# Four fused layers on eight cores: work moved between VectorE, ScalarE and GpSimd, all orders new, fewer products of zeros in the front

**Profile.** The page is one execution under the profiler, slowest core; times in us unless marked ns, Lnnn a source line. Parts: engine busy times, 40 slices in busy tenths (PEclk is TensorE's granted clock), DMA queues, the critical chain, the costliest instruction groups (busy, mean ns, idle before and its releaser), DMA issues.

```text
span 167.5 us, 3300 instructions; the slowest of 8 cores (166.4 to 167.5 us)
## 1 busy us (share of the span) xinstructions
PE 153.6 (92%) x1165; PEld 136.4 (81%) x1169; DVE 118.3 (71%) x312; ACT 106.6 (64%) x226; POOL 52.9 (32%) x48
## 2 busy tenths in 40 slices
PE   6659999799999999998998999999799899999992
PEld 2226697578998999996997897999689788999992
DVE  1899478585856979799997558858776677733152
ACT  3444467676967946647284785896659539983840
POOL 8022500895460051963825571010110011600000
PEclk9995999999999999999999999999999999999999
DMA  3999999998008505428000000000000000000012
GB/s 94 281 318 296 320 298 301 311 293 241 16 0 196 184 0 156 131 94 244 7 4 0 0 4 0 0 2 4 0 2 0 0 4 0 0 4 0 0 37 92
DMA packets 4815, 16.48 MB, mean 98 GB/s; under 512 B 544, under 2 KB 1184, under 8 KB 4416
## 3 DMA queue, kind: packets, MB, share of 16 engines
q1 hardware_dynamic: 4800, 16.27, 31.9%
HBM read 15.74 MB, written 0.52 MB: 97 GB/s over the span
## 4 chain that ended last, share of the span: by engine, by line
PE 67%; DVE 24%; issue 3%; POOL 2%; DMA 2%; ACT 1%; DVEq 0%
PE bank L1064 19%; PE bank L1030 19%; PE bank L858 6%; PE bank L879 4%; PE bank L861 3%; PE bank L893 3%; PE bank L970 2%; PE bank L843 2%; DVE stats L1797 2%; DVE gat_sco L1989 2%; DVE gat_sco L2004 2%; DVE ssum L2011 2%; PE bank L1201 2%; DMA cols<-in_cols 2%; DVE smax L1998 1%
## 5 line engine op out<-in xcount | busy, mean ns | idle before, releaser
L473 POOL TENSOR_TENSOR w_lo_ff<-w_ring,w_hi_ff 128x1024 fp32r<-128x1024 f32 x10 | 24.2, 2434 | 15.5 <-ACT w_hi_ff L571 13.3
L480 POOL TENSOR_TENSOR rstd<-var_eps,half_neg 128x2 f32<-128x2 f32 x12 | 9.0, 752 | 55.3 <-DVE var_eps L1630 29.3
L625 ACT ACTIVATE g_hi<-bank,cols 128x256 fp32r<-128x256 f32 x44 | 18.4, 479 | 11.4 <-PE bank L1030 11.4
L1064 PE MATMUL bank<-w_hi_ff,g_hi 128*128 128x256 f32 x80 | 21.2, 292 | 0.0
L1064 PE MATMUL bank<-w_lo_ff,g_hi 128*128 128x256 f32 x80 | 20.4, 283 | 0.0
L1838 DVE TENSOR_TENSOR g_lo<-bank,g_hi 128x512 fp32r<-128x512 f32 x22 | 14.9, 687 | 4.6 <-ACT bank L633 4.5
L633 ACT ACTIVATE bank<-bank,cols 128x256 f32<-128x256 f32 x44 | 17.9, 461 | 0.0
L1064 PEld LDWEIGHTS bank<-w_hi_ff,g_hi 128*128 128x128 f32 x80 | 15.2, 189 | 0.4
L1030 PE MATMUL bank<-h_hi,w_hi_ff 128*128 128x256 f32 x80 | 14.5, 285 | 0.9 <-ACT h_hi L610 0.7
L1064 PEld LDWEIGHTS bank<-w_lo_ff,g_hi 128*128 128x128 f32 x80 | 15.2, 190 | 0.0
L1030 PE MATMUL bank<-h_hi,w_lo_ff 128*128 128x256 f32 x80 | 14.9, 281 | 0.0
(11 more groups left out here) (244 smaller groups left out, 399.9 us busy)
## 6 DMA issues: line engine op xcount, KB each, us to landing
w_ring<-in_piece SPq DMA_DIRECT2D x14, 512.0 KB, 6.1
wmod_r<-in_wmod_r SPq DMA_DIRECT2D x1, 1536.0 KB, 11.9
wmod<-in_wmod SPq DMA_DIRECT2D x1, 1536.0 KB, 12.9
wmod<-in_wmod SPq DMA_DIRECT2D x1, 1024.0 KB, 9.3
adj<-in_adj SPq DMA_DIRECT2D x2, 440.0 KB, 14.9
X<-in_x SPq DMA_DIRECT2D x2, 256.0 KB, 3.9
wmod_a<-in_wmod_a SPq DMA_DIRECT2D x1, 512.0 KB, 6.0
w_gat_k<-in_w_gat_k SPq DMA_DIRECT2D x1, 512.0 KB, 14.9
```

The lines of the kernel that those rows point to most:

```text
L473: pool.tensor_tensor(piece(w_lo, i), w_ring[:, i % RING, 0:PIECES[i][2]], piece(w_hi, i), ALU.subtract).then_inc(w_lo_ready, 1)
L480: pool.tensor_tensor(rstd[:, own], var_eps[:, own], half_neg[:, :], ALU.pow).then_inc(rstd_ready, 1)
L625: act.activation(g_hi[b][:, 2 * j + i, :], bank[:, i * NTOK:(i + 1) * NTOK], MLPS[n][1], bias=col(f"{n}_b1", 2 * j + i)).then_inc(g_hi_rea ...
L1064: mm = pe.matmul(out_of(n, T * b + t), g[b][:, m, t * P:(t + 1) * P], w2(w, n, m), start=False, skip_group_check=True, stop=(last and m == ...
```

**Old kernel.**

| what | before |
|---|---|
| median of 3 runs | 168.78 us (168.73 to 168.89) |
| the profiled execution's own time, and its span | 169.4 us, 167.5 us |
| PE, PEld, DVE busy | 153.6, 136.4, 118.3 us |
| ACT, POOL busy | 106.6, 52.9 us |
| chain that ended last, by engine | PE 67%, DVE 24%, issue 3%, POOL 2% |

**Computes.**

```python
# layer 0: a diagonal state space (64 complex states), then an MLP of 1024
y = y + gate_a * s5(ln(y) * (1 + scale_a) + shift_a)
y = y + gate_ff * (gelu(mod(ln(y)) @ W1 + b1) @ W2 + b2)
# layer 1: graph attention to the first 20 nodes, 16 heads, 2 directions
sf = concat([v, q]) @ W_self.T + b_self
aff = where(mask, q_heads @ k_heads.T / 4, NEG) + label_bias
out = sf + sum_over_d(heads(softmax(aff) @ kv) @ Wout[d] + bout[d])
x = v + relu(out)
# layer 2: two gated MLPs, ssm (256 wide, exact gelu) and ff2 (512 wide)
x = x + gate * (gelu(mod(ln(x)) @ w1 + b1) @ w2 + b2)      # twice
# layer 3: attention with one head, then an MLP of 1024 (ff3)
x = x + softmax(Q @ K.T / 16) @ V @ proj_w + proj_b
x = x + gelu(film(rmsnorm(x)) @ mlp_w1 + mlp_b1) @ mlp_w2 + mlp_b2
```

**Patch.** The lists of SP, POOL, ACT, PE and DVE are all reordered. Work changes engine as follows, and the rests of weight pieces are made in two halves. GpSimd takes from VectorE the wave tables, the second batch's states and residuals of S5, the rest of the graph layer's features, the spread of keys over heads (one operation of 4 x 8 x 20 columns, where four stood), and the subtraction of the row maximum. ScalarE takes S5's normalized rows, the rounded copy of keys and the second query's bias. In ssm and ff2 ScalarE applies Gelu once, into SBUF, and VectorE rounds it; before, it applied it twice.

```diff
+            def s5_wave_part(i):
+                pool.tensor_tensor(wave_part[:, i, :, :].rearrange("p i (c f) -> p i c f", f=STEP),
+                                   trig[:, 3:5, :].unsqueeze(3).broadcast_to(grid),
+                                   trig[:, 1 - i:3 - i, :].unsqueeze(2).broadcast_to(grid), ALU.mult)\
+            def gat_KB(b):
+                pool.wait_ge(ga["keys"], b + 1)
+                pool.tensor_tensor(KB[b][:, :, :, :], keys[:, b, :, :].unsqueeze(2).broadcast_to([P, 4, HPK, NONGT]),
+                                   head_mask[:, :, :].unsqueeze(1).broadcast_to([P, 4, HPK, NONGT]), ALU.mult)\
+            def gat_shift(b, t):
+                pool.tensor_tensor(s[:, :, :], s[:, :, :],
+                                   smax[:, i, :].unsqueeze(2).broadcast_to([P, 2 * HEADS, NONGT]), ALU.subtract)\
+            def s5_states(b, t):
+                pool.tensor_tensor(zz[b][:, :, tok], zst[b][:, tok].unsqueeze(1).broadcast_to([P, 2, P]),
+                                   wave[:, :, tok], ALU.mult).then_inc(s5["z_ready"], 1)
...
+            def s5_rows(i):
+                act.activation(xn[:, i, :], X[:, i, :], ACT.Identity, bias=neg_mean[:, i:i + 1], scale=rstd[:, i:i + 1])\
...
+                    to = gt[:, u % HBANKS, i, :] if n in ("ssm", "ff2") else bank[:, i * NTOK:(i + 1) * NTOK]
+                    act.activation(to, bank[:, i * NTOK:(i + 1) * NTOK], MLPS[n][1],
...
+            def hidden_round(n, b, j):
+                    dve.tensor_copy(g_hi[b][:, 2 * j + i, :], gt[:, u % HBANKS, i, :]).then_inc(g_round_ready[u % HBANKS], 1)
...
-            first_warm(14)
+            still_early(1)
+            still_early(1)
             mod_rows_a()
+            first_warm(6)
             keep_warm(PS[2][:, :], 3)
...
             s5_scan(1)
-            s5_gated(0)
-            s5_residual(0)
-            s5_states(1)
+            residual("s5", 1)
             norm_stats("ff0", 0)
```

More of the change, by code:

```diff
@@ L156, in build_program @@
         w_gat_k = sb("w_gat_k", [P, K, 2 * D])
+        keys = sb("keys", [P, B, 4, NONGT])
         w_qpart = sb("w_qpart", [P, K, D])
@@ L307, in build_program @@
         g_ready, g_hi_ready = sem("g_ready"), sem("g_hi_ready")
+        g_round_ready = [sem(f"g_round_ready_{i}") for i in range(HBANKS)]
         hid_psum = [sem(f"hid_psum_{i}") for i in range(HBANKS)]
@@ L354, in tile_steps, with wait_g_hi @@
             return sum(1 + 2 * BANKS[e] for e in names[:names.index(n) + 1])
+        rounded = use("ssm", 0), use("ff3", 0)
+        def wait_g_hi(eng, u, n):
+            first, end = rounded
+            if first <= u < end:
+                eng.wait_ge(g_round_ready[u % HBANKS], 2 * ((u - first) // HBANKS) + n)
+            else:
+                eng.wait_ge(g_hi_ready, 2 * (u if u < first else u - end + first) + n)
         def wait_hidden(eng, u):
@@ L466, in constants, with piece_lo @@
                     .then_inc(consts_done, 1)
-            def piece_lo(i, after=None):
+            def piece_lo(i, h, after=None):
                 pool.wait_ge(w_hi_ready, i + 1)
@@ new lines, in s5_wave_sum, with gat_sf_lo, gat_kv_lo @@
+            def s5_wave_sum():
+                pool.wait_ge(wave_parts, 2)
+                pool.tensor_tensor(wave[:, :, :], wave_part[:, :, 0, :], wave_part[:, :, 1, :], ALU.add)\
+                    .then_inc(wave_tables, 1)
+            def gat_sf_lo(b):
+                pool.wait_ge(ga["sf_hi"], b + 1)
+                pool.tensor_tensor(h_lo[:, b, :, :], hT[:, b, :, :], h_hi[:, b, :, :], ALU.subtract)\
+                    .then_inc(ga["sf_lo"], 1)
+            def gat_kv_lo(b):
+                pool.wait_ge(ga["sf_lo"], b + 1)
+                pool.tensor_copy(kv_lo[b][:, :, :, :],
+                                 h_lo[:, b, :, 0:NONGT].unsqueeze(2).broadcast_to([P, K, HPC, NONGT]))\
+                    .then_inc(ga["kv_lo"], 1)
@@ L490, in _ @@
             constants()
+            s5_wave_part(0)
             inv_stds("s5", 0)
             inv_stds("s5", 1)
-            piece_lo(0)
+            s5_wave_part(1)
+            piece_lo(0, 0)
+            s5_wave_sum()
+            piece_lo(0, 1)
+            piece_lo(1, 0)
+            piece_lo(1, 1)
+            s5_states(1, 0)
+            s5_states(1, 1)
             inv_stds("ff0", 0)
-            piece_lo(1, after=(xn_ready, 5))
-            piece_lo(2)
-            piece_lo(3)
+            s5_residual(2)
+            piece_lo(2, 0)
+            s5_residual(3)
+            piece_lo(2, 1)
             inv_stds("ff0", 1)
[L499 to L506, removed]
+            piece_lo(3, 0)
+            piece_lo(3, 1)
+            piece_lo(4, 0)
+            piece_lo(4, 1)
+            piece_lo(5, 0)
+            piece_lo(5, 1)
+            piece_lo(6, 0)
+            piece_lo(6, 1)
+            piece_lo(7, 0)
+            piece_lo(7, 1)
+            gat_sf_lo(0)
+            piece_lo(8, 0)
+            gat_KB(0)
+            piece_lo(8, 1)
+            piece_lo(9, 0, after=(x_ready["ff0"], 1))
+            gat_kv_lo(0)
+            piece_lo(9, 1, after=(s5["scan_ready"], 2))
+            gat_sf_lo(1)
+            gat_shift(0, 0)
+            gat_KB(1)
+            gat_kv_lo(1)
+            gat_shift(0, 1)
             gat_weigh(0, 0)
+            piece_lo(10, 0)
             gat_weigh(0, 1)
+            gat_shift(1, 0)
+            gat_shift(1, 1)
+            piece_lo(10, 1, after=(ga["keys"], 1))
             gat_weigh(1, 0)
@@ L511, in _ @@
             inv_stds("ssm", 0)
-            piece_lo(12, after=(xn_ready, 10))
+            piece_lo(11, 0, after=(xn_ready, 9))
+            piece_lo(11, 1, after=(x_ready["ff0"], 2))
+            piece_lo(12, 0)
+            piece_lo(12, 1)
             inv_stds("ssm", 1)
-            piece_lo(13, after=(xn_ready, 11))
             inv_stds("ff2", 0)
+            piece_lo(13, 0)
             inv_stds("ff2", 1)
@@ L518, in _ @@
             inv_stds("att", 1)
+            piece_lo(13, 1, after=(xn_ready, 20))
             inv_stds("ff3", 0)
-            piece_lo(14)
+            piece_lo(14, 0)
+            piece_lo(14, 1, after=(h_lo_ready, 8))
             inv_stds("ff3", 1)
@@ L631, in hidden_full @@
                 bank = PS[2 + u % HBANKS]
+                if n in ("ssm", "ff2"):
+                    act.wait_ge(ga["s_psum"], T if n == "ssm" else NT)
+                    if u >= rounded[0] + HBANKS:
+                        wait_g_lo(act, u - HBANKS)
                 for i in range(2):
-                    act.activation(bank[:, i * NTOK:(i + 1) * NTOK], bank[:, i * NTOK:(i + 1) * NTOK], MLPS[n][1],
+                    to = gt[:, u % HBANKS, i, :] if n in ("ssm", "ff2") else bank[:, i * NTOK:(i + 1) * NTOK]
+                    act.activation(to, bank[:, i * NTOK:(i + 1) * NTOK], MLPS[n][1],
                                    bias=col(f"{n}_b1", 2 * j + i)).then_inc(g_ready, 1)
@@ L649, in gat_self_hi, with gat_kv_hi, gat_q1 @@
                 act.activation(h_hi[:, b, :, :], hT[:, b, :, :], ACT.Copy).then_inc(ga["sf_hi"], 1)
+            def gat_kv_hi(b):
+                act.wait_ge(ga["sf_hi"], b + 1)
+                act.activation(kv_hi[b][:, :, :, :],
+                               h_hi[:, b, :, 0:NONGT].unsqueeze(2).broadcast_to([P, K, HPC, NONGT]), ACT.Copy)\
+                    .then_inc(ga["kv_hi"], 1)
+            def gat_q1(b):
+                act.wait_ge(ga["q_psum"], 2 * b + 2)
+                for k in range(K):
+                    act.activation(QT[b][:, 1, k, :], XT[b][:, k * NTOK:(k + 1) * NTOK], ACT.Identity,
+                                   bias=col("bq", K + k)).then_inc(ga["q1_ready"], 1)
             def gat_q0(b):
@@ L712, in _ @@
             hidden_hi("ff0", 0, 1)
+            hidden_full("ff0", 0, 1)
             mod_rows("2")
-            hidden_full("ff0", 0, 1)
             hidden_hi("ff0", 0, 2)
@@ L776, in _ @@
             input_hi("ff2", 0, 0)
+            input_hi("ff2", 0, 1)
             input_full("ff2", 0, 0)
-            input_hi("ff2", 0, 1)
+            piece_hi(13)
             input_full("ff2", 0, 1)
-            hidden_hi("ff2", 0, 0)
-            hidden_hi("ff2", 0, 1)
             hidden_full("ff2", 0, 0)
@@ L982, in s5_diag_mm, with s5_out_mm @@
                                   s5_diag[:, k, :], start=(t == 0 and k == 0), stop=False, skip_group_check=True)
-            def s5_out_mm(b):
-                pe.wait_ge(s5["z_ready"], b + 1)
-                if b == 0:
+            def s5_out_mm(b, t):
+                pe.wait_ge(s5["z_ready"], T * b + t + 1)
+                if b == 0 and t == 0:
                     pe.wait_ge(s5_out_ready, 2)
-                for t in range(T):
-                    tok = slice(t * P, (t + 1) * P)
-                    for i in range(2):
-                        mm = pe.matmul(OUT[b][:, t * D:(t + 1) * D], zz[b][:, i, tok], s5_out[:, i, :], start=False,
-                                       stop=(i == 1), skip_group_check=True)
```

(200 more changed lines are left out.)

616 lines of the change are left out of this document (254 added, 362 removed).

**After the run.** New time over old: 1.0285, so slower.

The changed kernel is slower: 173.58 us (median of 4 runs, 173.01 to 174.47) against 168.83 us (168.73 to 168.97) for the kernel before; the ratio is 1.0285, with a 95% interval of 1.0238 to 1.0333. The profiled execution took 173.3 us, with a span of 171.6 us on its slowest core.

A forecast was written before the change was run, and what follows sets the result against it. The prediction took PE to bound most of the kernel, with a dependent chain in the front. Gains of 1.2, 0.9 and 0.3 us sum to 2.4 us, less 0.4 us: 166.8 us, 8 chances in 10 between 164.6 and 169.0.

The forecast's parts named there:

- 0.4 us of new waits: Whole kernel: new waits in the new orders of the engines' lists, 0.4 us taken off the 2.4 us gain.
- The term for ssm and ff2: In ssm and ff2: one Gelu and a rounding copy replace two Gelus, low parts start sooner; 0.3 us gained.
- The front: Up to ff0's first product: state product, bias split and wave tables move away, S5 update by tile; 1.2 us gained.
- The graph layer: Graph layer: four shifts leave VectorE; of the 0.77 and 1.06 us PE stood open, 0.9 us back.
- The zeros: Front: six zeros begun after the first modulation rows bring the clock up at about the same time, at no cost.
- strongest way to the slower side: Clock rises later in the front, GpSimd's queue delays the graph layer some 1.5 us: 169.8 us; slower overall 0.21.

**Why the prediction was wrong.**

**The main cause.** The kernel lost its time in two new idle stretches of PE and in the half clock behind them, and the larger one comes from the order of the loads. The list of SP asks for a weight piece that must wait for a free place in the ring ahead of two pieces whose places are free. These land at about 31 us, ScalarE rounds them ahead of ff0's input, and PE stands 1.2 to 3.1 us, longest on the slowest core, instead of 0.7 us. With those loads alone put back the changed kernel took 170.21 us instead of 173.58 us; with those loads alone moved in the kernel before, that took 173.55 us instead of 169.35 us (ratio 1.0258). VectorE's new order around ff2's first input made the second stretch, 2.0 us; put back alone, it brought the ratio to the kernel before from 1.0285 to 1.0174. With both put back the ratio is 1.0049 (1.0017 to 1.0082).

**Where the prediction failed.** It counted the work that changed engine and took the new orders for 0.4 us of new waits. That term failed: the two new waits alone were 3.1 and 2.0 us on the slowest core, and the half clock behind them came on top. The order of the loads had no term of its own. The term for ssm and ff2 had the wrong sign: 0.3 us were expected back as the rests of the hidden values came sooner, but the rest of ff2's input came later and opened PE for 2.0 us. Even with both orders put back, the stretch from ssm's first product with the rest to the end took 72.1 to 72.2 us, against 71.8 to 72.1 us before. The kernels' lists show both orders: an entry of SP's that waits for `w_lo_ready` ahead of entries that wait for nothing, and `input_lo("ff2", 0)` behind the statistics in VectorE's.

**The front.** This term failed too. 1.2 us were expected back from the state product and the wave tables leaving VectorE and from the S5 update by tile, but the front became longer. The transposes ahead of ff0 began at 29.46 to 30.29 us on the eight cores, all with a granted clock of 1.00 up to 30 us. In the kernel before they began at 29.02 to 29.29 us on the five cores with a clock of 1.00 between 12 and 20 us, and at 29.68 to 30.17 us on the three with 0.79 to 0.94. From S5's first product to those transposes the change did give 0.2 us (13.80 us, against 13.98 to 14.00 us on the five). More was lost ahead of it: PE's first transposes came at 13.54 to 14.38 us, against 12.13 to 13.18 us. x is asked for behind 512 KB of modulation weights, and VectorE waited for it on seven cores, 0.5 to 1.4 us, where it had waited on none. But on the eighth, which did not wait, the first transposes still came at 13.54 us: both parts of the rotation tables (1.42 us) now stand in VectorE's list ahead of the variance of the first rows, where they stood behind it. What each of the two costs, no run separates.

**The graph layer.** This term came out about as forecast. 0.9 us were expected back from PE's open time; PE was busy 20.00 of 20 us from 60 to 80 us (19.23 before) and 10.00 of 10 us from 87 to 97 us (8.94 before). On the core whose clock never fell, ff0's first product to ssm's first product with the rest took 63.2 us (31.39 to 94.59 us), against 63.96 us before (31.68 to 95.64 us): 0.8 us. With both orders put back it took 62.7 to 63.2 us on all eight cores, against 64.0 to 64.1 us. The stretch holds ff0 as well, so the graph layer's own share of this is not shown. PE waited for nothing there between 60 and 97 us on any core, so GpSimd's longer list did not hold it up.

**The zeros.** Fewer zeros in the front were expected to cost nothing, and no run shows that they did: with 14 in a row again and the six behind the modulation rows taken out, on top of both orders put back, the ratio was 1.0129 (1.0055 to 1.0204) instead of 1.0049 (1.0017 to 1.0082), as PE then sat idle for 4.4 to 5.3 us before its first transposes and had a low clock on all eight cores. As its strongest way to the slower side the prediction named a clock that rises late in the front and a GpSimd queue that holds up the graph layer. The clock was the right suspect in the wrong place: in the changed kernel every core had a granted clock of 1.00 up to 30 us, and PE waited for nothing in the graph layer.

**What the clock cost by itself.** With the late loads and the late rest left in, and PE kept at work on zeros in the two stretches, the kernel took 170.98 us instead of 173.58 us, and no core of the profiled execution had a low clock. So 2.6 us of the 4.75 us lost are the clock. The other 2.1 us hold the length of the waits and the longer front; this run does not divide them. The parts taken one by one do not add up, as each core loses its clock in some stretches and not in others, and the time is that of the worst of eight.

The Trainium skill, page "TensorE: Matmul & The Clock Gate", section "HAM oscillation — how this bites in real kernels", says that PE waiting for a transfer between products begins the next products at the lower rate. The trace agrees for the wait that goes back to a transfer: on the slowest core the granted clock was 0.61 behind 3.1 us. Behind the 2.0 us that PE waited for VectorE it was 0.57 on that core, and 1.00 on another that waited as long.

**What stays open.** The last 0.5% was not settled by a run of its own. The traces place it in the front: with both orders put back every core of the profiled execution was faster than before from ff0's first product to the end (134.7 to 135.4 us against 135.8 to 136.1 us), and four took 165.8 to 166.2 us in all, less than the fastest core before (166.4 us). But the slowest took 168.2 us, as it lost 1.5 us up to S5's first product behind an idle stretch of 2.09 us, at a granted clock of 0.79. The clock is not the whole of it, as in another execution a core with a mean clock of 1.000 took 169.4 us. Putting x ahead of the modulation weights again, and the variance ahead of the rotation tables, was not tried.

**What to carry to other kernels.**

Read a list of loads like a list of instructions: an entry that waits for a place in a ring holds up every entry behind it, so those with free places go first, in the order in which they are needed. Count what a new wait on PE costs twice, its length and the products behind it at half rate, and look at the slowest of all cores, since the wait and the fall of the clock hit some cores and spare others. Zeros helped in the stretch where PE would otherwise have stood idle (2.6 us here); zeros that ended 4.4 to 5.3 us before the next product did not hold the clock.

**What the runs showed of the hardware.**

PE lost its clock after a wait as short as 1.95 us, but not each time: with the loads put back, the opening in ff2 was 1.95 to 1.98 us on all eight cores, and three of them had granted clocks of 0.72 to 0.73 between 106 and 112 us, the other five 1.00. Ahead of ff0 in the changed kernel the clock fell behind waits of 1.95, 2.28, 2.68 and 3.15 us and stayed up behind 1.16, 1.76, 2.29 and 2.31 us, so the length of the wait alone does not decide it. PE's openings of 0.33 and 1.39 us in ff2, with products between them, cost no core its clock.

VectorE's sum of two SBUF tensors took 1.50 to 1.51 us on all eight cores where it began within a GpSimd subtraction, and 0.42 us otherwise. The tile's own view in the changed kernel on core 6, durations as min/median/max in ns:

```profile
L1996 DVE TENSOR_TENSOR X<-X,upd x6: 416/418/1512, 102.1 to 119.8; 128x256 f32<-128x256 f32 x6
```

The one of 1,512 ns ended at 110.72 us, just behind the subtraction that ran from 109.14 to 110.43 us, and gave 1.1 us of the 2.0 us by which the rest came late. With VectorE's order put back as well as the loads', the same sums fell outside the subtraction and took 0.41 to 0.43 us. The Trainium skill, page "VectorE: DVE Perf Modes", section "Two Vector instructions with no wait between them", says that what an instruction with two SBUF tensor inputs reads second goes through an interface shared with GpSimd. The trace agrees: in the kernel before, too, such a sum of twice the width took 0.69 us alone and 1.98 us beside GpSimd.
